# Layer-norm scaling on ScalarE, and low parts of x subtracted from PSUM, in a two-layer convolution and state-space kernel

## The edit

The layer norm's subtraction and scaling of y goes from VectorE (step 8) to ScalarE, as scale and bias. The bias, minus mean times the factor, is made on GpSimd by two further small operations, and all of GpSimd's work on the factors stands ahead of the drive of step 7 instead of behind it. ScalarE copies x only once from PSUM, rounded, and VectorE subtracts that from the PSUM bank itself, so a bank is held until VectorE has read it. The subtractions move from steps 10, 14 and 15 to 9, 13 and 14; GpSimd no longer waits for them or for the normalising. In iteration -1 the input projections go to other banks, a broadcast of C moves from step 9 to 12, a warm-up of two matmuls goes, and the first decay no longer waits for a copy of x.

```diff
@@ banks and counts
-            early = {(-2, "xin1"): 0, (-2, "xin2"): 1, (-1, "xin0"): 0, (-1, "dt2"): 1}.get((n.off, name))
+            early = {(-2, "xin1"): ("far", 0), (-2, "xin2"): ("far", 1), (-1, "xin0"): ("cps", 0), (-1, "xin2"): ("gather", 0),
+                     (-1, "dt2"): ("far", 1)}
...
-            return {"xin": [(xin_set, i)], "conv": [(pre_set, i)], "xp": [(low_low, "x")],
+            return {"xin": [(xlow_set, i)], "conv": [(pre_set, i)], "xp": [(low_low, "x")],
@@ TensorE, emit
-                    if n.off == -1 and s == 9:
-                        spread_c(n.shift(1), 0, 1 - par)
...
-                        warm_up(2, win_a)
...
+                    if n.off == -1 and s == 12:
+                        spread_c(n.shift(1), 0, 1 - par)
@@ ScalarE
-                nc.scalar.activation(xin_whole[:, m, :, 1:SIDE + 1], o[:, 0:TH].rearrange("p (r w) -> p r w", w=SIDE), ACT.Copy)
...
+            def normalise(n):
+
+                act.wait_ge(shift_set.sem, shift_set.after(n, "x"))
+                for j in range(ND):
+                    nc.scalar.activation(yt[:, j, :], yt[:, j, :], ACT.Identity, bias=rstd[:, 3, j:j + 1],
+                                         scale=rstd[:, 1, j:j + 1]).then_inc(normed.sem, 1)
...
-                    if m == 0:
-                        act.wait_ge(xin_set.sem, xin_set.after(n, "0"))
...
                 if X and s == 8 and not early:
                     take_xin(n, 0)
+                if O and s == 8:
+                    normalise(n)
@@ GpSimd
-                if on("O", n) and s == 8:
-                    pool.wait_ge(normed.sem, normed.after(n, f"{ND - 1}"))
-                if on("X", n) and s in (10, 14, 15):
-                    pool.wait_ge(xlow_set.sem, xlow_set.after(n, f"{(10, 14, 15).index(s)}"))
...
+            def row_scales(n):
+
+                pool.wait_ge(mv_set.sem, mv_set.after(n, "x"))
+                nc.gpsimd.tensor_scalar(rstd[:, 0, :], mv[:, :, 1], EPS, 1.0, ALU.add, ALU.mult).then_inc(veps_set.sem, 1)
+                nc.gpsimd.tensor_scalar(rstd[:, 2, :], mv[:, :, 0], -1.0, 1.0, ALU.mult, ALU.mult).then_inc(veps_set.sem, 1)
...
+                nc.gpsimd.tensor_tensor(rstd[:, 1, :], rstd[:, 0, :], mhalf[:], ALU.pow).then_inc(rstd_set.sem, 1)
+                pool.wait_ge(rstd_set.sem, rstd_set.after(n, "x"))
+                nc.gpsimd.tensor_tensor(rstd[:, 3, :], rstd[:, 1, :], rstd[:, 2, :], ALU.mult).then_inc(shift_set.sem, 1)
...
+                    if O and s == 7:
+                        row_scales(n)
@@ VectorE
-                high, low_part, whole = (v[:, m, :, 1:SIDE + 1] for v in (*xin, xin_whole))
+                whole = bank(n, f"xin{m}")[:, 0:TH].rearrange("p (r w) -> p r w", w=SIDE)
+                high, low_part = (v[:, m, :, 1:SIDE + 1] for v in xin)
...
-                    if O and s == 8:
-                        dve.wait_ge(rstd_set.sem, rstd_set.after(n, "x"))
-                        for j in range(ND):
-                            nc.vector.tensor_scalar(yt[:, j, :], yt[:, j, :], mv[:, j, 0:1], rstd[:, 1, j:j + 1],
-                                                    ALU.subtract, ALU.mult).then_inc(normed.sem, 1)
...
-                    if X and n.off >= 0 and s in (10, 14, 15):
-                        x_low(n, (10, 14, 15).index(s))
+                    if X and n.off >= 0 and s in (9, 13, 14):
+                        x_low(n, (9, 13, 14).index(s))
```

More of the change, by code:

```diff
@@ L160, in layer0 @@
         xin_flat = [part.rearrange("p m r w -> p m (r w)") for part in (xin[0][:], xin[1])]
-        xin_whole = shared.weights[:, EARLY:EARLY + np.prod(ROOM[1:])].rearrange("p (m r w) -> p m r w", m=ND, r=ROWS + 2)
         pre, u = sb("pre", [P, ND, TC]), sb("u", [P, ND, TC])
@@ L184, in layer0 @@
         st6, mv = sb("st6", [P, ND, 6]), sb("mv", [P, ND, 2])
-        rstd = sb("rstd", [P, 2, ND])
+        rstd = sb("rstd", [P, 4, ND])
         og = sb("og", [P, ND, TC])
@@ L218, in place @@
                 return "fill", 0
-            early = {(-2, "xin1"): 0, (-2, "xin2"): 1, (-1, "xin0"): 0, (-1, "dt2"): 1}.get((n.off, name))
-            return ("fill", bank_of[name]) if early is None else ("far", early)
+            early = {(-2, "xin1"): ("far", 0), (-2, "xin2"): ("far", 1), (-1, "xin0"): ("cps", 0), (-1, "xin2"): ("gather", 0),
+                     (-1, "dt2"): ("far", 1)}
+            return early.get((n.off, name), ("fill", bank_of[name]))
         def bank(n, name):
             what, i = place(n, name)
-            return (fill if what == "fill" else far)[:, i, :]
+            return cps[:] if what == "cps" else {"fill": fill, "far": far, "gather": gather}[what][:, i, :]
         ahead = lambda k: [(f"{s}", "S", 1) for s in range(k, ST)] + [(f"{s}", "A", 1) for s in range(k)]
@@ L255, in layer0 @@
         mv_set = count("mv_set", [("x", "O", 1)])
-        veps_set, rstd_set = count("veps_set", [("x", "O", 1)]), count("rstd_set", [("x", "O", 1)])
+        veps_set, rstd_set = count("veps_set", [("x", "O", 2)]), count("rstd_set", [("x", "O", 1)])
+        shift_set = count("shift_set", [("x", "O", 1)])
         normed = count("normed", [(f"{j}", "O", 1) for j in range(ND)])
@@ L378, in x_in @@
                     pe.wait_ge(*((first_in, 16 * len(first)) if n.off == -2 else (rest_in, 16 * len(rest))))
+                if (n.off, m) == (-1, 2):
+                    pe.wait_ge(mergedone, ND)
                 rows = bass.ds((n.off + 2) * TC, TH)
@@ L461, in spread_c @@
                     pe.wait_ge(scaled.sem, scaled.after(n.shift(-1), f"{ST - 1}"))
+                else:
+                    pe.wait_ge(xlow_set.sem, xlow_set.after(n.shift(-1), "0"))
                 nc.tensor.matmul(cps[:, 0:TC], pick_r[:, ST + s:ST + s + 1].broadcast_to([P, P]), low[:, par, :],
@@ L479, in gather_up @@
                         pe.wait_ge(mergedone, ND)
+                        pe.wait_ge(xlow_set.sem, xlow_set.after(n.shift(-1), "2"))
                 else:
@@ L808, in after_vector @@
                     pool.wait_ge(gated.sem, gated.after(n, "x"))
+            def row_scales(n):
+                pool.wait_ge(mv_set.sem, mv_set.after(n, "x"))
+                nc.gpsimd.tensor_scalar(rstd[:, 0, :], mv[:, :, 1], EPS, 1.0, ALU.add, ALU.mult).then_inc(veps_set.sem, 1)
+                nc.gpsimd.tensor_scalar(rstd[:, 2, :], mv[:, :, 0], -1.0, 1.0, ALU.mult, ALU.mult).then_inc(veps_set.sem, 1)
+                pool.wait_ge(veps_set.sem, veps_set.after(n, "x"))
+                pool.wait_ge(half_set, 1)
+                nc.gpsimd.tensor_tensor(rstd[:, 1, :], rstd[:, 0, :], mhalf[:], ALU.pow).then_inc(rstd_set.sem, 1)
+                pool.wait_ge(rstd_set.sem, rstd_set.after(n, "x"))
+                nc.gpsimd.tensor_tensor(rstd[:, 3, :], rstd[:, 1, :], rstd[:, 2, :], ALU.mult).then_inc(shift_set.sem, 1)
             def scale_third(n, s):
@@ L841, in emit @@
                                                 ALU.mult).then_inc(driven.sem, 2 if state == 1 else 1)
[L843 to L849, removed]
             def next_variants():
```

## The program it belongs to

```python
xz = jnp.einsum('bhwc,oc->bhwo', x_hwc, in_proj_w)         # 384 + 384 channels
xin, z = jnp.split(xz, 2, axis=-1)
conv = depthwise_3x3(xin) + conv_b
x_flat = silu(conv)
xp = jnp.einsum('bld,od->blo', x_flat, x_proj_w)           # 12 for dt, 16 B, 16 C
delta = jax.nn.softplus(dt + dt_proj_b)
h = exp(delta * A) * h + delta * u * B                     # 16 states
y = sum over states of h * C, + u * D_param
mu = out.mean(axis=-1, keepdims=True)
var = out.var(axis=-1, keepdims=True)
out = (out - mu) * jax.lax.rsqrt(var + EPS) * ln_g + ln_b  # over 384 channels
out = out * _silu(z)                                       # then two projections
```

## Baseline

| | |
|---|---|
| median of 3 runs | 760.13 us (759.98 to 762.66) |
| the profiled execution | 762.66 us |
| its span, slowest core | 760.9 us (752.8 to 760.9) |
| VectorE busy | 540.7 us (71%) |
| ScalarE busy | 387.9 us (51%) |
| GpSimd busy | 398.4 us (52%) |
| TensorE matmul busy | 639.1 us (84%) |
| scans into the far banks, L930 | 160, 1001 ns each |
| drives, L840 | 95, 2668 ns each |

### One profiled run, no edit

The page is one execution under the profiler, slowest core; times in us unless marked ns, Lnnn a source line. Parts: engine busy times, 40 slices in busy tenths (PEclk is TensorE's granted clock), DMA queues, the critical chain, the costliest instruction groups (busy, mean ns, idle before and its releaser), DMA issues. The chain is left out here.

```text
span 760.9 us, 10834 instructions; the slowest of 8 cores (752.8 to 760.9 us)
## 1 busy us (share of the span) xinstructions
PE 639.1 (84%) x3876; PEld 534.7 (70%) x3876; DVE 540.7 (71%) x849; ACT 387.9 (51%) x761; POOL 398.4 (52%) x270
## 2 busy tenths in 40 slices
PE   8977878778967977796756478769999999999998
PEld 5756558456834864584545355459999999999998
DVE  5299899899989999997898997388233342442434
ACT  3367666686677676665655663145233132231233
POOL 1079779787977988797778882376000000000000
PEclk9999799899999998999668878789999999999999
DMA  8154556465535445567623310030000000000000
GB/s 170 37 87 122 83 87 108 89 90 86 107 79 91 90 107 77 82 102 131 207 81 98 84 61 1 14 80 1 1 12 2 12 12 1 12 13 2 13 1 24
DMA packets 38693, 48.67 MB, mean 64 GB/s; under 512 B 7152, under 2 KB 37872, under 8 KB 38384
## 3 DMA queue, kind: packets, MB, share of 16 engines
q1 hardware_dynamic: 35520, 44.36, 30.1%
q10 hardware_dynamic: 3120, 3.62, 1.7%
HBM read 45.90 MB, written 2.06 MB: 63 GB/s over the span
## 5 line engine op out<-in xcount | busy, mean ns | idle before, releaser
L840 POOL TENSOR_TENSOR drive<-du,brow 128x1152 f32<-128x1152 f32 x95 | 253.4, 2668 | 38.6 <-DVE du L941 38.6
L930 DVE TENSOR_TENSOR_SCAN hst<-far,carry,drive 128x384 f32<-128x384 f32 x160 | 156.0, 1001 | 7.9 <-ACT far L677 7.8
L677 ACT ACTIVATE far<-delta,aneg 128x384 f32<-128x384 f32 x192 | 110.9, 584 | 84.2 <-DVE hst L930 77.6
L467 PE MATMUL gather<-ident,prod 128*128 128x128 f32 x864 | 126.2, 298 | 22.1 <-ACT gather L677 21.9
L819 POOL TENSOR_TENSOR prod<-hst,crow 128x384 f32<-128x384 f32 x96 | 98.5, 1027 | 72.0 <-DVE hst L930 29.3
L467 PEld LDWEIGHTS gather<-ident,prod 128*128 128x128 f32 x864 | 112.3, 154 | 29.8 <-issue 26.7
L1338 PE MATMUL wps<-xm,weights 128*128 128x144 f32 x768 | 129.1, 291 | 0.8 <-POOL tpm L1266 0.8
L1242 POOL TENSOR_SCALAR trs<-tmv 96x3 f32<-96x3 f32 x16 | 4.5, 283 | 205.7 <-DVE tmv L1552 205.1
L1338 PEld LDWEIGHTS wps<-xm,weights 128*128 128x128 f32 x768 | 108.1, 192 | 3.3 <-issue 1.4
L462 PE MATMUL cps<-low,pick_r 128*128 128x384 f32 x96 | 47.0, 489 | 73.2 <-DVE prod L920 73.1
L462 PEld LDWEIGHTS cps<-low,pick_r 128*128 128x128 f32 x96 | 19.2, 200 | 107.6 <-DVE prod L920 100.7
(11 more groups left out here) (199 smaller groups left out, 1153.3 us busy)
## 6 DMA issues: line engine op xcount, KB each, us to landing
brow<-rows_dram SPq DMA_DIRECT2D x96, 192.0 KB, 4.0
crow<-crows_dram SPq DMA_DIRECT2D x96, 192.0 KB, 4.0
out_dram<-x_a SPq DMA_DIRECT2D x8, 144.0 KB, 1.8
weights<-wmm_dram ACTq DMA_DIRECT2D x1, 1024.0 KB, 10.4
weights<-wkt_dram ACTq DMA_DIRECT2D x1, 1024.0 KB, 13.7
x_a<-x_dram SPq DMA_DIRECT2D x1, 936.0 KB, 8.8
out_dram<-x_b SPq DMA_DIRECT2D x8, 72.0 KB, 2.0
weights<-wmt_dram ACTq DMA_DIRECT2D x1, 512.0 KB, 15.0
```

The lines of the kernel that those rows point to most:

```text
L467: return nc.tensor.matmul(gather_flat[:, bass.ts(b, P)], src[:, b % ND, bass.ts(b // ND, P)], ident[:], is_transpose=True, start=(s == "ud ...
L677: nc.scalar.activation(decay[m], delta[:, par, m, :], ACT.Exp, scale=aneg[:, m, s:s + 1]).then_inc(decayed.sem, 1)
L840: nc.gpsimd.tensor_tensor(drive[:, t % RING], du[:], brow[:, t % RING, :].unsqueeze(1).broadcast_to([P, ND, TC]), ALU.mult).then_inc(drive ...
L930: nc.vector.tensor_tensor_scan(hst[:, s % RING, m, :], decay[m], drive[:, s % RING, m, :], carry[:, s, m:m + 1] if n.off else 0.0, ALU.mul ...
```

## A guess before measuring

VectorE was taken to bound layer 0's scan loop, its savings counting only where no other engine soon stops it. Terms 3.5 + 1.2 + 2.5 = 7.2 us took 760.1 to 752.9 us, range 746.5 to 758.5.

## On the chip

Faster: a run takes 0.94% less time than it did.

The changed kernel took 753.89 us (median of 5 runs, 753.52 to 756.06). The kernel before, run beside it, took 762.66 us (759.98 to 801.53); its run of 801.53 us fell in a slower state of the chip, which the ratio leaves out. The ratio is 0.9906 with a 95% interval of [0.9879, 0.9934]: faster by 0.94%, about 7.2 us. In the two profiled executions the span of the slowest core fell from 760.9 to 751.7 us.

A forecast was written before the change was run, and what follows sets the result against it.

The forecast's parts named there:

- Ahead of the first scan: Before layer 0's first scan: two subtractions fall from 6.12 us to 0.7 us each, scan 4.7 us earlier, 3.5 us kept.
- In the loop: Step 8 of the scan loop: VectorE's 1.44 us wait for factors and 1.26 us normalising go, 2.7 us a chunk.
- 0.3 us in each: Chunks 1 to 4: the scan into the gather bank awaits the transpose behind x_proj, leaving 0.3 us each, 1.2 in all.
- The subtractions: Low parts of x in the loop: same VectorE cost from PSUM, and GpSimd's shorter waits buy nothing while VectorE is full.
- Iteration 4: Last of chunks 1 to 4, with an x projection: counted at 0.3 us gained, like the three before it.
- Iteration 5: Chunk 5, without x_proj: the same wait and normalising come out nearly whole, 2.5 us gained.
- The tail: After the loop: three scalings move engine and one small product is added, 0 us.
- The rival: Scans of steps 8 to 12 wait 1.5 us in four chunks, early gain lost: 761 us; no chance of its own.

## Afterwards

### Why the prediction held in sum, and where its terms missed

The forecast was 752.9 us, and 753.89 us was measured; the gain of 7.2 us came out, made of terms that each missed somewhat. The mechanisms ahead of the first scan and in the loop were the ones that the runs showed. That the misses, some too low and some too high, cancelled in the sum is luck.

**The main cause.** Two things moved off VectorE's way, of about the same weight. With the scaling of y alone put back on VectorE, its factors again behind GpSimd's drive and GpSimd again waiting for it, the changed kernel took 759.62 us (ratio to before 0.9977 instead of 0.9906), so by the ratios the scaling is worth about 5.4 us. With the copies in SBUF put back for the three early subtractions alone it took 757.60 us (0.9957), so their source in PSUM is worth about 3.9 us. The two make 9.3 us, 2.1 more than the change as a whole brought; the loss shown below, 0.43 us in each of three iterations, is 1.3 of that, and the interval of the change's own ratio alone leaves 2 us either way.

**Ahead of the first scan: mechanism right, size too small.** The prediction said that two subtractions took 6.12 us because they ran beside GpSimd's drives, that from PSUM they would take 0.7 us each, and that of 4.7 us gained the convolutions would leave 3.5. The 3.5 was not worked out: the reason given for it, that the convolutions start earlier only by what one subtraction shrinks, comes to 3.06 - 0.7 = 2.4 us. From PSUM they took 0.65 us each, the first scan came 6.0 us earlier in the mean of the cores, and 4.7 were left at the first statistics of y. On one core of the changed kernel all 18 subtractions took 0.63 to 0.66 us, whatever GpSimd did beside them. What the drives did was shown both ways. In the kernel before, with GpSimd's first drives held until the subtractions were over, the two took 1.22 us. In the changed kernel with the SBUF copies they took 6.08 us again. The Trainium skill has this in "SBUF — State Buffer", section "Who interferes with whom": a VectorE instruction with two inputs in SBUF contends with a GpSimd instruction that reads SBUF, one with at most one such input, outside the two-port modes, does not. The traces agree: 6.12 and 6.08 us for two with both inputs in SBUF beside drives, 1.2 us with one in PSUM.

What the prediction left out is that neither half of the early gain comes alone. Taking the contention away without moving the banks made the first scan 6.2 us earlier and the kernel no faster (762.70 us, ratio 1.0027 with the interval [0.9996, 1.0058]), since ScalarE then waited 3.04 us for the third input projection with the decays behind it. Moving the banks while keeping the SBUF copies put the first statistics only 0.8 us earlier. In the changed kernel, with both, they came 4.7 us earlier. The bank moves were not tried without the other early edits, nor with the drives held back.

**In the loop: the right limit, a wrong size.** The prediction said that of 2.7 us taken off VectorE in step 8 only 0.3 would be left in a full iteration, because the scan into the gather bank needs the first transpose behind the x projection. That limit was there: on one core the scan waited 1.18 us behind a projection of 3.04 us and 2.42 us behind one of 4.04 us. With two thirds of the projection left out the wait went and an iteration fell from 69.68 to 68.00 us, 2.6 us below the 70.58 with the scaling put back, while the kernel before did not move (70.14 to 70.16), as its own wait for the factors and its scaling covered the projection.

But the step "0.3 us in each" took one iteration, with the projection at 4.04 us, for all. What counts is the stretch of TensorE from the start of the transposes ahead of the projection to its end, read on all cores of the changed kernel. With the scaling put back every iteration lasted 70.55 to 70.60 us. In 10 of 24 iterations the stretch took 5.7 to 6.2 us, and eight of these lasted 70.3 to 70.5 us, a gain of about 0.2 us and so near the forecast. In the other 14 it took 4.6 to 4.9 us, and they lasted 68.9 to 69.3 us, a gain of 1.3 us and more. Over all cores the scaling was worth 70.58 - 69.68 = 0.9 us in an iteration.

**The subtractions: a term that was not zero.** The prediction said that the low parts cost VectorE the same from PSUM. The operation did, 0.65 us against 0.69. But with the scaling put back, the loop with the new subtractions ran at 70.58 us an iteration against 70.14 before: 0.43 us slower. Two waits show it in the traces, alike in every one of these iterations: the product of step 15 now waits 0.25 us, until just after TensorE has spread its C, and a scan of the next iteration waits 0.73 to 0.74 us for TensorE's transposes instead of 0.50. The move to steps 9, 13 and 14 is the likely cause, since VectorE no longer has a subtraction to do in step 15 while TensorE works off its output projection and convolutions; that was argued from the traces and not tried, and neither were the two other edits of this part, GpSimd no longer waiting for the subtractions and the PSUM bank held until VectorE has read it. This miss and the one above are of opposite sign, which is why the net gain of 0.46 us an iteration stands near the 0.3 forecast.

**Iteration 4: a term that did not come.** The prediction counted 0.3 us in this iteration as in the three before it. Here another limit stands: ScalarE is late with its decays. Its queue issues transfers of weights, and behind them a small transfer of rows took 1.45 to 4.90 us to issue on the cores of the kernels before and after, where it took 0.3 us in iterations 1 to 3. Where VectorE then waited for the decay behind that issue, the wait was 1.6 to 1.7 us shorter than the issue on six cores of the changed kernel, and 2.7 to 2.9 us shorter on six cores with the scaling put back. The difference, about 1.2 us, is what the scaling takes on VectorE: taken off, it was waited for instead. The interval with this iteration took 73.9 us, against 73.0 before and 72.4 with the scaling put back, but the cores of one execution differ by 4 us and more in it.

**Iteration 5 and the tail.** The 2.5 us forecast where there is no x projection came out as 2.3. The tail gained 0.4 us where 0 was forecast.

**The rival.** The prediction's way to 761 us was that ScalarE, with three scalings between two decays, would be late. In iterations 1 to 3 it was not: the scans into the far banks waited 0.4 us for decays in each, as before, and ScalarE's busy time went from 387.9 to 388.8 us in all, since three copies of x paid for three scalings. In iteration 4 something of it may be seen: VectorE waited 1.18 to 1.19 us for ScalarE's part of the step sizes on every core, and 0.36 to 0.63 us with the scaling put back. That is about 0.6 us once, where the rival counted 1.5 us in each of four chunks.

### What to carry to other kernels

When work goes off a full engine, look at who else arrives in the same stretch: the gain ends where the next engine's chain ends, and leaving that chain out of both kernels shows it (here 1.7 us an iteration in one, nothing in the other). If two engines slow each other in a stretch, ending that is half of the work: look behind the stretch for the in-order engine that takes the gain back. Before a chain on an engine is given a length, read it in several iterations and on several cores, and look for the iteration in which another engine is the limit.

### What the runs showed of the hardware

The x projection, the same six matmuls each time, comes behind nine transposes that start after TensorE has stood idle for 2.87 us. In iterations 1 to 3 of five cores it took from 2.56 to 4.10 us in the kernel before and from 2.74 to 4.10 us in the changed one. Three stretches of one core of the changed kernel, each cut to a projection (first the length, then busy us of TensorE, weight loads, VectorE, ScalarE and GpSimd, the granted clock, DMA share and GB/s):

```profile
139.10:142.80 3.70, 3.70 (x8) 1.24 (x7) 3.15 (x4) 0.76 (x2) 3.46 (x5) 0.57 0.20 54
278.40:282.45 4.05, 4.05 (x8) 1.28 (x7) 2.20 (x3) 0.14 (x1) 3.97 (x4) 0.52 0.24 44
209.10:211.97 2.87, 2.87 (x8) 1.08 (x7) 2.26 (x3) 0.20 (x1) 2.79 (x3) 0.74 0.20 69
```

The granted clock was 0.57, 0.52 and 0.74, so the longer the projection took, the more of it ran at the lower of the two levels, 1.2 GHz. In the kernel before this had no effect, and the iterations were 70.11 to 70.20 us on all cores; in the changed kernel it became visible, from 68.85 to 71.00 us.

In the kernel before with its first drives held back, a subtraction of 128 x 480 with both operands in SBUF took 2.90 us beside a drive of 2.67 us that had started 0.28 us ahead of it, instead of 0.6 us with none: it ended 0.5 us after the drive. With one operand in PSUM it took 0.65 us beside the drives.
